# Folded values of cross attention 1 built in the slots of layer 0's feed-forward part

**Profile.** One profiled execution on the slowest core, in us unless ns is written; L12 is line 12 of the kernel. 1 busy time (PEld: TensorE's weight loads), 2 busy tenths in 40 slices (PEclk: granted clock), 3 DMA queues, 4 the chain that ended last, 5 costly groups with the idle time before them and its releaser, 6 DMA issues. The chain is left out here.

```text
span 2463.9 us, 36495 instructions
## 1 busy us (share of the span) xinstructions
PE 1799.4 (73%) x12157; PEld 1133.0 (46%) x12168; DVE 1842.0 (75%) x4628; ACT 1338.7 (54%) x3347; POOL 871.7 (35%) x921
## 2 busy tenths in 40 slices
PE   8849999999867877755545554867999999344554
PEld 4513333333346666644434442544767777133333
DVE  4678888888258888869999995534666665699998
ACT  2106666666523434421888888739888852233333
POOL 2510000000058677533333330003634633355553
PEclk9958999999868989867676765687999999566766
DMA  2011111111010000000000001000000000000000
GB/s 74 17 26 28 28 30 30 30 29 22 22 49 12 31 12 12 5 1 1 1 1 1 1 1 54 13 17 1 18 1 1 1 1 1 32 13 13 13 14 17
DMA packets 42808, 41.55 MB, mean 17 GB/s; under 512 B 16054, under 2 KB 34670, under 8 KB 42622
## 3 DMA queue, kind: packets, MB, share of 16 engines
q1 hardware_dynamic: 42622, 39.23, 5.9%
HBM read 22.03 MB, written 4.19 MB: 11 GB/s over the span
## 5 line engine op out<-in xcount | busy, mean ns | idle before, releaser
L763 ACT ACTIVATE ST<-ST,aexp 128x1 f32<-128x1 f32 x2046 | 582.7, 375 | 54.9 <-PEq L57 54.9
L597 ACT ACTIVATE PT<-PS 128x512 f32<-128x512 f32 x576 | 309.8, 597 | 220.8 <-PE PS L482 189.6
L558 DVE CUSTOM_DVE_ANT_0 junk<-PS,maskw 128x128 bf16<-128x128 f32 (+3 forms) x512 | 226.4, 486 | 34.5 <-PE PS L459 34.4
L459 PE MATMUL PS<-KT,QT 48*128 48x512 bf16 (+3 forms) x768 | 190.2, 352 | 54.1 <-DMA QT<-QS 33.0
L94 PE MATMUL PS<-ident,X 128*128 128x128 f32 x320 | 78.7, 334 | 188.5 <-DVE X L128 172.5
L94 PE MATMUL PS<-ident,j_t 128*128 128x128 f32 x320 | 77.0, 424 | 165.6 <-ACT j_t L1954 136.7
L561 DVE TENSOR_REDUCE MX<-PS 128x1 f32<-128x512 f32 x256 | 164.5, 684 | 28.2 <-PE PS L459 25.3
L501 PE MATMUL PS<-PT,VP 128*32 128x256 f32 (+1 forms) x2560 | 185.0, 371 | 0.0
L1715 PE MATMUL PS<-L_xattn_VW,l_pT 112*128 112x256 f32 x704 | 159.4, 382 | 9.3 <-DVE i_xb L1741 6.5
L123 POOL TENSOR_TENSOR n_rs<-n_ve,neghalf 128x1 f32<-128x1 f32 x96 | 110.3, 1166 | 153.1 <-DVE n_ve L118 153.1
L631 POOL TENSOR_SCALAR nm<-MX 128x16 f32<-128x16 f32 x32 | 6.5, 204 | 432.2 <-DVE MX L564 432.2
(11 more groups left out here) (314 smaller groups left out, 4479.7 us busy)
## 6 DMA issues: line engine op xcount, KB each, us to landing
KT<-KS SPq DMA_DIRECT2D x192, 32.0 KB, 2.0
QT<-QS SPq DMA_DIRECT2D x192, 32.0 KB, 2.0
xs<-in_x SPq DMA_DIRECT2D x8, 512.0 KB
cx<-in_x SPq DMA_DIRECT2D x32, 128.0 KB, 2.0
out<-j_xn SPq DMA_DIRECT2D x32, 128.0 KB, 1.7
QT<-NMT SPq DMA_DIRECT2D x192, 2.0 KB
f_raw<-in_L_ffn_w SPq DMA_DIRECT2D x2, 1024.0 KB, 5.4
j_raw<-in_L_ffn_w SPq DMA_DIRECT2D x2, 1024.0 KB, 5.1
```

The source lines that it names most:

```text
L459: T.matmul(bank(u % 3)[:, 0:w * P], QT[i % R][rows, qt * P:(qt + 1) * P], KT[i % R][rows, k0 * P:(k0 + w) * P], start=True, stop=True).the ...
L558: V.tensor_tensor_reduce(junk[u % 3][:, 0:w * P], bank(u % 3)[:, 0:w * P], maskw[:, BANK - w * P:], 1.0, NEG, ALU.add, ALU.max, MX[i % 2][ ...
L597: C.activation(PT[n % 4][:, 2 * pr + e, 0:w], bank(3 + u % 3)[:, 0:w], ACT.Exp, scale=0.25).then_inc(e_done, 1)
L763: C.activation(self.ST[:, m, t:t + 1], self.ST[:, m, t - 1:t] if t else self.zero[:, :], ACT.Tanh, bias=self.BU[:, m, t:t + 1], scale=self ...
```

**Timings so far.**

| what | value |
|---|---|
| time, median of 3 runs | 2463.09 us (2459.82 to 2463.49) |
| the profiled execution's own time | 2465.59 us |
| its span | 2463.9 us, 36495 instructions, granted clock 0.825 |
| TensorE matmuls (PE) | 1799.4 us busy, 73% |
| VectorE (DVE) | 1842.0 us, 75% |
| ScalarE (ACT) | 1338.7 us, 54% |
| GpSimd (POOL) | 871.7 us, 35% |

**Reference program.**

```python
x = layernorm(x + L0_attn(x))            # causal self attention
x = layernorm(x + L0_xattn(x, ctx_768))  # cross attention 0, 16 heads of 16
x = layernorm(x + L0_ffn(x))             # bit_linear, depthwise conv, silu, bit_linear
x = layernorm(x + L1_attn(x))            # state = tanh(state * exp(A) + x @ B_w.T + B_b), 1024 steps
x = layernorm(x + L1_xattn(x, ctx_768))  # cross attention 1
x = layernorm(x + L1_ffn(x))

def L1_xattn(x, context):                # context: 4 x 77 x 192
    q = (x @ Wq).reshape(B, Nq, 16, 64)
    k = (context @ Wk).reshape(B, 77, 16, 64)
    v = (context @ Wv).reshape(B, 77, 16, 64)
    attn = softmax(einsum('bqhd,bkhd->bhqk', q, k) / 8)
    out = einsum('bhqk,bkhd->bqhd', attn, v).reshape(B, Nq, 1024)
    return out @ Wo + bo
```

**Change tried.** The class `Cross` with its stages `keys` and `values` gives way to `WideCross`. Its `host` is called by the feed-forward part of layer 0, and in each slot j from 1 to 32 that stage now does one unit of it: two units turn the context, eight project the values of 128 columns each, and 22 make two pieces of VW each. TensorE does a unit behind its own matmuls of the slot and writes it to bank 7; ACT copies it out behind the Silu; POOL lays the values of two heads apart (a product of 128 x 154) behind its own work, for the unit of the next slot. The second matmul of the feed-forward part moves from bank 7 to bank 3 for this. The stage `values` is gone; `keys` no longer loads or turns the context nor loads Wo, and takes 90 steps of the recurrence instead of 60; the attention takes 15 in a slot instead of 14. M and, later, two rings of the last feed-forward part (`h`, `hn`) are laid into the place Q, which holds XQ, RS and the ternary weights of layer 0's feed-forward part.

```diff
+    class WideCross:
+        FIRST, PROJ, PIECES = 1, 3, 11
+        PAD = VR
+            self.units = [[(t // VN, t % VN) for t in (2 * u, 2 * u + 1)] for u in range(VN * B // 2)]
...
+        def unit(self, j):
+            k = j - self.FIRST
+            if 0 <= k < 2:
+                return "turn", k
+            if 2 <= k < 2 + self.nblk:
+                return "values", k - 2
+            if 2 + self.nblk <= k < 2 + self.nblk + len(self.units):
+                return "pieces", k - 2 - self.nblk
+            return None, 0
+        def sp(self):
+            SP.dma_start(self.ctx_s, A["ctx_768"].rearrange("b k c -> k b c")).then_inc(self.ctx_in, 16)
+            for k, n in self.cw:
+                SP.dma_start(self.wv[0:n, k, :], A[self.L + "Wv"][k * P:k * P + n, :]).then_inc(self.w_in, 16)
+            SP.wait_ge(self.made, 2 + self.nblk)
+            SP.dma_start(self.wo, A[self.L + "Wo"].rearrange("(k p) n -> p k n", p=P)).then_inc(self.o_in, 16)
+        def pe(self, j):
+            kind, n = self.unit(j)
+            if kind is None:
+                return
+            if j > self.FIRST:
+                T.wait_ge(self.read, j - self.FIRST)
...
+            else:
+                T.wait_ge(self.o_in, 16)
+                T.wait_ge(self.filled, self.need[n][-1] + 1)
+                for x, (b, i) in enumerate(self.units[n]):
+                    for e in self.blocks[i]:
+                        at = self.PAD + VR * i - self.wdt * e
+                        last = T.matmul(bank(7)[0:VR, x * D:(x + 1) * D], self.VX[:, (8 * b + e) % 3, at:at + VR], self.wo[:, e, :],
+                                        start=e == self.blocks[i][0], stop=e == self.blocks[i][-1])
+            last.then_inc(self.made, 1)
+        def act(self, j):
...
+            C.wait_ge(self.made, j - self.FIRST + 1)
...
+                if b == b1:
+                    last = C.copy(self.VW[:, i:i + 2, b, :], bank(7)[0:VR, :].rearrange("p (a d) -> p a d", a=2))
+                else:
+                    C.copy(self.VW[:, i, b, :], bank(7)[0:VR, 0:D])
+                    last = C.copy(self.VW[:, i1, b1, :], bank(7)[0:VR, D:2 * D])
+            last.then_inc(self.read, 1)
+        def pool(self, j):
...
+            kind, n = self.unit(j + 1)
+            if kind == "pieces":
...
+                for e in self.fresh[n]:
+                    b, k = e // 8, e % 8
+                    if e >= 3:
+                        G.wait_ge(self.made, 2 + self.nblk + self.last[e - 3] + 1)
+                    G.tensor_tensor(self.VX[:, e % 3, self.PAD:self.PAD + self.wdt].rearrange("p (h k) -> p h k", h=2),
+                                    self.vT[:, k, b * NCTX:(b + 1) * NCTX].unsqueeze(1).broadcast_to([P, 2, NCTX]),
+                                    self.hm[:, :].unsqueeze(2).broadcast_to([P, 2, NCTX]), ALU.mult).then_inc(self.filled, 1)
+        def keys(self, act_more, bo):
+            T.wait_ge(k_in, 32)
+            for j in range(nblk):
+                ...
+                last.then_inc(proj, 1)
+            T.wait_ge(w_in, 32)
+            for k in range(KD):
+                T.wait_ge(proj_done, 2 * k + 2)
...
+            act_more(90)
-        def values(self):
...
-            act()        # in keys and in values: self.act_more(60)
     def ffn0_and_recurrence(R, XQ, RS, w1, w2, wide):
+        wide.host(st, ctx)
...
                 if on(d):
                     T.wait_ge(f_hqT, d + 1)
                     if d >= 1:
-                        T.wait_ge(f_y, d)
+                        T.wait_ge(R.fed, d)
                     for k in range(KH):
-                        last = T.matmul(bank(7)[:, 0:D], hqT[d % 2][:, k * P:(k + 1) * P], w2.wT[:, k, :], start=k == 0, stop=k == KH - 1)
+                        last = T.matmul(bank(3)[:, 0:D], hqT[d % 2][:, k * P:(k + 1) * P], w2.wT[:, k, :], start=k == 0, stop=k == KH - 1)
...
+                wide.pe(j)
                 if on(d):
                     T.wait_ge(f_xn, d + 1)
-                    if d >= 1:
-                        T.wait_ge(R.fed, d)
...
                     C.activation(g[b % 2][:, :, :], g[b % 2][:, :, :], ACT.Silu).then_inc(f_silu, 1)
+                wide.act(j)
                 if j >= 8:
                     R.act_states(9)
...
                     nF.pool_rstd(d)
+                wide.pool(j)
     def cross_layer1(R, w1, w2, x):
-        x = Cross(1)
-        x.prepare(R.act_states)
+        x.keys(R.act_states, bo)
...
-                R.act_states(5)
+                R.act_states(6)
     def ffn1(w1, w2, store):
-        h, hn = ring(ctx, "j_h", 3, [P, HID]), ring(ctx, "j_hn", 3, [P, HID])
+        h, hn = [[store[:, (3 * m + u) * HID:(3 * m + u + 1) * HID] for u in range(3)] for m in range(2)]
...
+    Q = sb(mid, "Q", [P, nx + B * W + 2 * nw])
+    wide = WideCross(late, Q[:, 0:KD * B * SC].rearrange("p (k b n) -> p k b n", k=KD, b=B))
+    ffn0_and_recurrence(R, XQ, RS, f1, f2, wide)
...
+    cross_layer1(R, j1, j2, wide)
+    ffn1(j1, j2, Q)
```

More of the change, by code:

```diff
@@ L659, in decoder, with __init__ @@
     class Ternary:
-        def __init__(self, ctx, name, dram, rows, cols):
+        def __init__(self, ctx, name, dram, rows, cols, wT=None):
             self.name, self.dram, self.rows, self.cols = name, dram, rows, cols
-            self.wT = sb(ctx, name, [P, cols // P, rows], BF16)
+            self.wT = sb(ctx, name, [P, cols // P, rows], BF16) if wT is None else wT
             self.scale = sb(ctx, name + "_scale", [P, 1])
@@ L817, in act @@
                     C.copy(self.DwT[:, k - 2, :], of).then_inc(self.copied, 1)
[L820 to L838, removed]
-            else:
[L840 to L864, removed]
-            st, pre = Stage(nc, L + "keys"), ExitStack()
[L866 to L876, removed]
@@ new lines, in decoder, with __init__, host, dve_heads @@
+    class WideCross:
+        FIRST, PROJ, PIECES = 1, 3, 11
+        PAD = VR
+        def __init__(self, ctx, M):
+            self.L, self.dh, self.nblk, self.hb, self.wdt, self.inner = "L1_xattn_", 64, 8, 2, 2 * NCTX, 1024
+            self.M = M
+            self.VW = sb(ctx, self.L + "VW", [VR, VN, B, D])
+            self.ctxT, self.hm = sb(ctx, self.L + "ctxT", [P, 2, B * NCTX]), sb(ctx, self.L + "hm", [P, 2])
+            self.cw = ((0, P), (1, DC - P))
+            self.blocks = [sorted({112 * i // self.wdt, (112 * i + 111) // self.wdt}) for i in range(VN)]
+            self.units = [[(t // VN, t % VN) for t in (2 * u, 2 * u + 1)] for u in range(VN * B // 2)]
+            self.need = [sorted({8 * b + j for b, i in unit for j in self.blocks[i]}) for unit in self.units]
+            self.last = [max(u for u, n in enumerate(self.need) if e in n) for e in range(8 * B)]
+            self.fresh = [[e for e in n if all(e not in m for m in self.need[:u])] for u, n in enumerate(self.need)]
+        def host(self, st, ctx):
+            L = self.L
+            self.w, self.vT = sb(ctx, L + "w", [P, 2 * self.inner]), sb(ctx, L + "vT", [P, self.nblk, B * NCTX])
+            self.VX = sb(ctx, L + "VX", [P, 3, 384])
+            self.ctx_s = self.VX[0:NCTX, 0:2, :].rearrange("p a n -> p (a n)").rearrange("p (b c) -> p b c", b=B)
+            self.wv, self.wo = self.w[:, :].rearrange("p (k n) -> p k n", k=2), self.w[:, :].rearrange("p (k n) -> p k n", k=8)
+            self.ctx_in, self.w_in, self.o_in, self.made, self.read, self.hm_step, self.zeroed, self.filled = st.sems(
+                "x_ctx x_wv x_wo x_made x_read x_hm x_zeroed x_filled")
+        def unit(self, j):
[13 more added lines that the diff above has]
+            SP.dma_start(self.wo, A[self.L + "Wo"].rearrange("(k p) n -> p k n", p=P)).then_inc(self.o_in, 16)
+        def dve_heads(self):
+            for h in range(2):
+                for e in range(2):
+                    V.memset(self.hm[64 * h:64 * h + 64, e:e + 1], float(e == h)).then_inc(self.hm_step, 1)
+        def pe(self, j):
[4 more added lines that the diff above has]
+                T.wait_ge(self.read, j - self.FIRST)
+            if kind == "turn":
+                T.wait_ge(self.ctx_in, 16)
+                k, m = self.cw[n]
+                for b in range(B):
+                    last = T.transpose(bank(7)[0:m, b * NCTX:(b + 1) * NCTX], self.ctx_s[:, b, k * P:k * P + m], ident[0:NCTX, 0:NCTX])
+            elif kind == "values":
+                T.wait_ge(self.w_in, 32)
+                for k, m in self.cw:
+                    last = T.matmul(bank(7)[:, 0:B * NCTX], self.wv[0:m, k, n * P:(n + 1) * P], self.ctxT[0:m, k, :], start=k == 0, stop=k == 1)
+            else:
+                T.wait_ge(self.o_in, 16)
[7 more added lines that the diff above has]
+        def act(self, j):
+            kind, n = self.unit(j)
+            if kind is None:
+                return
+            C.wait_ge(self.made, j - self.FIRST + 1)
+            if kind == "turn":
+                m = self.cw[n][1]
+                last = C.copy(self.ctxT[0:m, n, :], bank(7)[0:m, 0:B * NCTX])
```

(225 more changed lines are left out.)

**Forecast.** VectorE was taken to set the period in layer 0's feed-forward slots, TensorE to be nearly always busy in cross attention 1. Sum: 2463.1 - 72.1 - 3 + 5 + 2 = 2395 us, range 2384 to 2406 us.

**Outcome.** Run time went down by 2.7%.

The changed kernel takes 2396.92 us (median of 4 runs, 2393.78 to 2400.36) against 2463.29 us for the kernel before, measured beside it (4 runs). The ratio is 0.973, 95% interval 0.9718 to 0.9742. The profiled execution took 2395.88 us, with a span of 2394.2 us and a granted clock of 0.838.

A forecast was written before the change was run, and what follows sets the result against it.

The forecast's parts named there:

- The removed stage: Values stage of cross attention 1, 1580.4 to 1652.5 us: its removal takes all 72.1 us off the path that sets the end.
- The keys stage: Keys of cross attention 1: loses context turning and Wo's load, recurrence grows to 90 steps (50.2 us); gain only 3 us.
- The feed-forward part: Layer 0's feed-forward part: copies and matmuls fit into waits, POOL's products do not come free; 5 us added in all.
- The size of a product: POOL's 32 new products in layer 0's feed-forward part: 154 columns each, about 0.3 us each.
- The rate behind it: Layer 0's feed-forward part: eight VectorE taps take 2.80 us during POOL's 1.90 us operation, 2.18 us without it.
- The attention itself: Cross attention 1: one recurrence step more per slot, 0.56 us on ACT, absorbed except while the pipeline fills; 2 us added.
- The way to the other side: Layer 0's feed-forward part: products hold VectorE 61 us, copies add 19 us unhidden; about 2468 us, chance of slower 0.02.

**Why the prediction was right, and where its terms were off.**

The change took 66.4 us off the kernel (2463.3 to 2396.9 us), and the main cause is one number: the stage that folded the values of cross attention 1, 72.1 us beside which nothing ran but the recurrence, is gone from the path. The work is not cheaper: with the same units put into a stage of their own behind the feed-forward part, that stage lasted 91.5 us and the kernel took 2483.5 us, 0.8% more than before the change. The work is hidden because the feed-forward part is bound by VectorE, and the units use the other engines: an ACT copy of 0.57 us fell into a wait of 1.9 us, and the matmuls into time in which TensorE was idle (before the change it was busy for 217.8 of the stage's 442.6 us). The forecast time was 2395 us, 1.9 us under the measured one.

- The removed stage, forecast at 72.1 us off the path: right to the tenth, by the starts of the stages.
- The keys stage, forecast to gain 3 us although its recurrence grew from 60 steps to 90: it gained 2.4 us. The 90 steps took 50.18 us on ACT and ended 2 us before VectorE's last copy, so they did not bind. The first matmul of the key projection came 5.4 us after the stage's start instead of 8.2 us, since the context no longer has to be loaded and turned. Some of it was given back: the first 64 matmuls with the keys took 10.17 us instead of 8.64 us, as the granted clock was 0.60 in their first 3.9 us, where it had been 1.00 before; in the projection ahead of them it was 0.50, the lower level, in both kernels.
- The feed-forward part, forecast to grow by 5 us through POOL's products: it grew by 6.0 us. The mechanism was the one named. Without the products the stage lasted 443.6 us, with them 448.6 us, with each of them done twice 455.1 us. The size of a product was off: it was scaled to 0.3 us by its 154 columns, and takes 0.45 us; each cost the stage 0.16 to 0.20 us (5.1 and 6.5 us over 32 products). The rate behind it was misread as well. The forecast took it that eight taps (the multiply-adds of the convolution on VectorE) last 2.80 instead of 2.18 us while POOL's operation of 1.90 us runs; in the trace only the first of the eight meets that operation, for its last 0.8 us, and takes all of the 0.62 us. The 5 us do not follow from these figures either (32 products of 0.3 us would cost 9.6 us if VectorE stood still for all of it, and 3 us at 0.62 us for 1.90), so that they came near is in part luck.
- The attention itself, forecast to lose 2 us while its pipeline fills, because of one step of the recurrence more in a slot: it lost 0.4 us, no more than the last feed-forward part differs between the two profiles (0.7 us) with the same work. ACT is busier there by 4.2 us in 100, TensorE as before at 98 us in 100.
- The way to the other side, POOL's products holding VectorE for 1.9 us each and the copies on ACT hiding behind nothing: neither happened. A product cost the stage about a fifth of a microsecond, and ACT still waited 1.87 us for VectorE ahead of its Silu.

Stage by stage the sum forecast was -68.1 us; the same four stages measured -72.1 - 2.4 + 6.0 + 0.4 = -68.1 us in the profiles. The agreement to a tenth is luck, since three terms were off by 0.6 to 1.6 us and cancel, and with the same instructions the attention took 4.6 us more in two other profiles.

What a product does to the taps can be read from single taps. The changed kernel's first taps of the stage beside two operations of POOL, and one of the second taps beside a product:

```profile
1088.76 1.91 POOL L1573 TENSOR_TENSOR f_c<-f_h,f_cw 128x1024 f32<-128x1024 f32 x1
1088.84 5.52 DVE L1491 SCALAR_TENSOR_TENSOR f_g<-f_h,f_cw,f_c 128x128 f32<-128x128 f32 x8 [0.68 <-POOL f_c L1575]
...
1090.75 1.89 POOL L1575 TENSOR_TENSOR f_c<-f_c,f_cb 128x1024 f32<-128x1024 f32 x1
...
1448.10 0.45 POOL L933 TENSOR_TENSOR L_xattn_VX<-L_xattn_vT,L_xattn_hm 128x154 f32<-128x154 f32 x1
1448.16 0.54 DVE L1491 SCALAR_TENSOR_TENSOR f_g<-f_h,f_cw,f_g 128x128 f32<-128x128 f32 x1
```

A tap takes 0.34 us by itself. In the changed kernel 61 of the 512 taps start while a product or an operation of 1.90 us runs on POOL, and each of them ends 0.14 to 0.15 us after that operation's end. In the first three lines two of the eight taps, held one after the other, take 1.98 and 2.05 us. In the last two the tap starts 0.06 us after the product and takes 0.54 us, so the product of 0.45 us costs it 0.20 us. A tap that was already running when a product started kept its 0.34 us. The trace also shows an exception: POOL's operation on one column (0.59 us, a power) holds no tap; the 30 taps that lie wholly within it take 0.34 to 0.35 us.

On this contention, the Trainium skill's page "SBUF — State Buffer", section "SBUF: two separate sides", says that VectorE and GpSimd share one pair of ports, that an operation of VectorE with two inputs in SBUF contends for it with one of GpSimd that reads SBUF, and that the one that starts first keeps it for the whole instruction while the other is blocked. The trace agrees for the products and the operations of 1.90 us, which hold a tap of 0.34 us for up to 2.05 us, and not for the operation of 0.59 us on one column, beside which taps take at most 0.35 us.

The hold was there before the change, too: the first taps of the stage, each set of which meets the end of an operation of 1.90 us, were busy for 93.9 us in the kernel before and the second taps for 69.8 us, with the same shape and number. That these 24 us could be won was not tried.

**What to carry to other kernels.**

A preparation stage between two barriers, in which one engine waits for the next, is worth its length, less what the moved work costs there (here 72.1 and 6.0 us), if that work fits into the waits of an earlier stage that another engine binds; look there for the engine that sets the period, and give the hosted work to the others. Price what is hosted by what it does to that binding engine, not by its own busy time: here TensorE got 40 us more to do (258.3 against 217.8 us busy in the stage) and ACT 14 us (329.4 against 315.6 us) for 0.9 us at most, while 14 us of products on POOL (32 of 0.45 us) cost 5.1 us. For work on POOL beside a VectorE that sets the pace, look at which VectorE operation starts while it runs. Work that rode along in the removed stage (here 60 steps of a recurrence) needs a new place too, and the stage that takes it has to be checked for a new longest chain.

**What the runs showed of the hardware.**

POOL's products were hardly slowed by the taps in turn: a product took 0.44 us in the run with a stage of its own, where VectorE was idle, and 0.45 us beside the taps (0.48 to 0.49 us for the second of two in a row, whose row starts 0.04 us before the first one's ends). One product of the 32 took 0.89 us: when it began, VectorE was in its operation f_hq<-f_tmp, between two tensors in SBUF, and the product ended 0.30 us after that. So POOL may be held as well; no run was made on it.

Cross attention 1 differed by 4.6 us between runs with the same instructions in it, and the granted clock shows where the two kinds part. The third and fourth slice of 20 us of the stage, the changed kernel and then the one with the products done twice (the columns of the earlier trace rows, the clock third from the end):

```profile
1621.72:1641.72 20.00, 14.84 (x51) 7.92 (x50) 12.78 (x20) 19.58 (x58) 9.03 (x8) 0.91 0.01 1
1641.72:1661.72 20.00, 19.02 (x84) 14.12 (x85) 12.97 (x21) 18.86 (x59) 12.53 (x10) 1.00 0.00 1
```

```profile
1626.57:1646.57 20.00, 15.95 (x50) 8.38 (x49) 12.78 (x20) 18.22 (x53) 7.53 (x8) 0.83 0.00 0
1646.57:1666.57 20.00, 18.18 (x66) 12.26 (x64) 9.22 (x16) 16.54 (x54) 12.78 (x8) 0.83 0.00 0
```

In the first kernel the granted clock is 1.00, the upper of its two levels (2.4 GHz), from 60 us on; in the second it is 0.83 for these two slices, and only 66 matmuls fit where 84 did. In the two slices ahead of that TensorE did nearly the same in both: 5.3 us busy in the first and 14.8 us in the second, there at 0.59 and 0.60, so mostly at the lower level (1.2 GHz). What makes the clock return sooner or later there is open. It is a reason to compare stages, and not only whole times, where a difference of 5 us is to be explained.
